# Flamingo block with a mixture of experts: the first stage rebuilt by chunks, with x also loaded transposed and the first norm folded into weights and bias

## What was changed

The host gives x a second time, transposed. The values are a product of the weights with this raw transposed x: the mean is taken out by subtracting each weight column's mean from the weights, and dots and norms are taken of `values + deviation * bias`, which is the value vector times its row's deviation (the cosine doesn't see that factor). The first `normalise`, `transpose1` and `lead` are gone. Inverse text norms and deviations of a chunk are transposed into rows, stored to memory and loaded back to all partitions by DMA, in place of the diagonals. VectorE scales the dots and adds them to x itself; ScalarE normalises the sum. Text, statistics and loads run a few chunks ahead. The raw routed weights that were loaded early are loaded once the router's scores of all chunks are done. The loops of the stage are unrolled.

```diff
 SyncE
-            for i in range(4):
-                sp.dma_start(CTX[0:KT, :, i * q:(i + 1) * q], ctx_k[:, :, i * q:(i + 1) * q]).then_inc(ld_ctx[i], 16)
...
+            load_ctx(0)
+            load_x(0)
...
+            load_xt(0)
+            load_ctx(1)
+            load_x(1)
+            load_ctx(2)
+            load_xt(1)
+            load_x(2)
+            load_ctx(3)
+            load_xt(2)
+            load_x(3)
...
-            sp.wait_ge(t_mm, NC)
-            for m in range(EARLY):
-                load_raw(m)
...
             sp.wait_ge(r_mm, NC)
-            for m in range(EARLY, LATE):
+            for m in range(LATE):
                 load_raw(m)
 GpSimd
-            def diagonal(c, first=False):
...
-            def add_attention(c):
...
+            def broadcast_scales(c):
+                pool.wait_ge(sct, c + 1)
+                pool.dma_start(scales[c:c + 1, :].rearrange("o (r q) -> (o r) q", q=P), SCT[:, c % 2, :])\
+                    .then_inc(st_sc, 16)
+                pool.wait_ge(st_sc, (c + 1) * 16)
+                if c >= 3:
+                    pool.wait_ge(cos_done, (c - 2) * 2)
+                pool.dma_start(BC[c % 3].rearrange("p a n -> p (a n)"), scales[c, :].partition_broadcast(P))\
+                    .then_inc(ld_bc[c % 3], 16)
+            for c in range(3):
+                broadcast_scales(c)
+            for c in range(NC):
+                cut(c)
+                if c + 3 < NC:
+                    broadcast_scales(c + 3)
 ScalarE
+            def value_squares(c):
+                act.wait_ge(vt, c + 1)
+                if c >= 1:
+                    act.wait_ge(n_mm, c)
+                act.activation(SQV, VT[c % 2], ACT.Square).then_inc(v_sqr, 1)
...
+            def normalise2(c):
+                act.wait_ge(nmr_ready, c + 1)
...
+                for k in range(TPC):
+                    t = c * TPC + k
+                    last = act.activation(XL2[:, k, :], X[:, t, :], ACT.Identity, bias=nmr[:, t:t + 1],
+                                          scale=rs2[:, t:t + 1])
+                last.then_inc(xl2, 1)
...
+            for c in range(NC):
+                if c >= 1:
+                    lag(c - 1)
+                if c + 2 < NC:
+                    scale_rows(c + 2)
+                if c == 1:
+                    act.wait_ge(ld_shared, 48)
+                for n in PIECES[c]:
+                    weights_hi(n)
+                deviation2(c)
+                if c + 3 < NC:
+                    deviation1(c + 3)
+                    text_norms(c + 3)
+                if c + 1 < NC:
+                    value_squares(c + 1)
+                normalise2(c)
+                if c + 4 < NC:
+                    text(c + 4)
+                if c + 1 < NC:
+                    value_norms(c + 1)
 VectorE
+            def biased_values(c):
+                dve.wait_ge(v_mm, c + 1)
+                dve.wait_ge(ld_bc[c % 3], (c // 3 + 1) * 16)
...
+                dve.scalar_tensor_tensor(out=VT[c % 2], in0=BC[c % 3][:, 1, :], scalar=bvc[:, :], in1=bank[5][:, :],
+                                         op0=ALU.mult, op1=ALU.add).then_inc(vt, 1)
...
             def attend(c):
...
+                        last = dve.scalar_tensor_tensor(out=W[:, 2 * u + i, :], in0=BC[c % 3][:, 0, u * S:(u + 1) * S],
+                                                        scalar=cap[:, t:t + 1], in1=bank[u][:, i * D:(i + 1) * D],
                                                         op0=ALU.min, op1=ALU.mult)
                     last.then_inc(cos_done, 1)
+                for u in range(2):
+                    dve.wait_ge(cos_done, c * 2 + (u + 1))
+                    for i in range(2):
+                        t = c * TPC + 2 * u + i
+                        last = dve.scalar_tensor_tensor(out=X[:, t, :], in0=W[:, 2 * u + i, :], scalar=rvt[:, t:t + 1],
+                                                        in1=X[:, t, :], op0=ALU.mult, op1=ALU.add)
+                    last.then_inc(added, 1)
...
+            statistics1(3)
+            text_scales(2)
+            for c in range(NC):
+                value_scales(c)
                 attend(c)
...
                 statistics2(c)
+                if c + 1 < NC:
+                    biased_values(c + 1)
+                scales2(c)
+                if c + 3 < NC:
+                    text_scales(c + 3)
+                for n in PIECES[c]:
+                    weights_lo(n)
+                if c + 4 < NC:
+                    statistics1(c + 4)
```

More of the change, by code:

```diff
@@ L62, in flamingo_block @@
     xtd = nc.dram_tensor("xtd", (NC * P, 2 * KD * CW), F16, kind="Internal").ap()
+    scales = nc.dram_tensor("scales", (NC, 2 * CW), F32, kind="Internal").ap()
     slot_token = nc.dram_tensor("slot_token", (P * NBLK, 1), I32, kind="Internal").ap()
@@ L143, in flamingo_block, with ring, of @@
         SHST = arena([WSH])
[L144 to L148, removed]
-        SQV = arena([CW])
-        M = arena([TPC, D])
-        DG = arena([TPC, P])
+        def ring(n, shape):
+            return [arena(shape) for _ in range(n)]
+        CTX = ring(4, [2, CW])
+        XT = ring(3, [KD, CW])
+        TT = ring(5, [CW])
+        SQT = ring(2, [CW])
+        BC = ring(3, [2, CW])
+        VT = ring(2, [CW])
+        SQV = arena([CW])
+        W = arena([TPC, D])
+        st1 = arena([NT, 6])
+        st2 = arena([NT, 6])
+        mv1 = arena([NT, 2])
+        mv2 = arena([NT, 2])
+        SC = arena([NC, 2 * TPC])
+        rstd1, tn, vn, rv, rvt, cap, sd2, rs2, nmr = [arena([NT]) for _ in range(9)]
         SLOT = 2 * WE
-        arena_at[0] = E * SLOT - 2 * 2 * TOK
-        CTX_FROM = -(-arena_at[0] // SLOT)
-        CTX = arena([2, TOK])
+        def of(c):
+            return slice(c * TPC, (c + 1) * TPC)
         stage_f = STAGE[:, :, :].rearrange("p a b -> p (a b)")
@@ L212, in flamingo_block @@
         ld_ctx = [sem(f"ld_ctx{i}") for i in range(4)]
-        ld_x = [sem(f"ld_x{i}") for i in range(4)]
+        ld_xt = [sem(f"ld_xt{i}") for i in range(3)]
+        ld_x = [sem(f"ld_x{i}") for i in range(NC)]
         ld_shared = sem("ld_shared")
@@ L226, in flamingo_block @@
         tgs_done = sem("tgs_done")
+        own_small = sem("own_small")
+        mean_mm = sem("mean_mm")
+        wv_ready = sem("wv_ready")
+        eps_ready = sem("eps_ready")
         t_mm = sem("t_mm")
@@ L232, in flamingo_block @@
         rt_ready = sem("rt_ready")
-        ve1_ready = sem("ve1_ready")
+        ag1 = sem("ag1")
         sd1_ready = sem("sd1_ready")
[L235 to L239, removed]
+        sc_t = sem("sc_t")
+        sct = sem("sct")
+        st_sc = sem("st_sc")
+        ld_bc = [sem(f"ld_bc{i}") for i in range(3)]
         v_mm = sem("v_mm")
+        vt = sem("vt")
         v_sqr = sem("v_sqr")
-        v_sq = sem("v_sq")
-        dg = sem("dg")
-        rb = sem("rb")
         n_mm = sem("n_mm")
         vn_sq = sem("vn_sq")
-        rv_own = sem("rv_own")
-        rv_ready = sem("rv_ready")
-        m_ready = sem("m_ready")
         dot = sem("dot")
@@ L252, in flamingo_block @@
         cos_done = sem("cos_done")
[L253 to L256, removed]
+        ag2 = sem("ag2")
         sd2_ready = sem("sd2_ready")
+        nmr_ready = sem("nmr_ready")
         xl2 = sem("xl2")
@@ L558, in deviation1 @@
[L558 to L569, removed]
@@ L586, in scales @@
-            def scales(c, first=False):
-                act.wait_ge(rv_ready, c + 1)
-                act.wait_ge(rb, c + 1)
-                for u in range(2):
-                    if not first:
-                        act.wait_ge(added, c * 2 + (u - 1))
-                    for i in range(2):
-                        last = act.activation(M[:, 2 * u + i, :], bank[6][:, u * D:(u + 1) * D], ACT.Copy,
-                                              scale=rv[:, 2 * u + i:2 * u + i + 1])
-                    last.then_inc(m_ready, 1)
@@ L597, in lag, with text_norms, deviation1 @@
-            def lag(c, first=False):
+                act.activation(SQT[c % 2], bank[6][:, :], ACT.Square, bias=btc[:, :]).then_inc(t_sq, 1)
+                if c + 4 < NC:
+                    act.dma_start(CTX[c % 4][0:KT], ctx_k[:, :, (c + 4) * CW:(c + 5) * CW]).then_inc(ld_ctx[c % 4], 16)
+            def text_norms(c):
+                act.wait_ge(t_norm, c + 1)
+                act.activation(tn[:, of(c)], bank[2][:, 0:TPC], ACT.Sqrt).then_inc(t_sqrt, 1)
+            def deviation1(c):
+                act.wait_ge(ag1, c + 1)
+                if c == 0:
+                    act.wait_ge(eps_ready, 1)
+                act.activation(SC[:, c, TPC:2 * TPC], mv1[:, of(c), 1], ACT.Sqrt, bias=eps[:, :]).then_inc(sd1_ready, 1)
@@ L598, in lag @@
+            def lag(c):
                 for u in range(2):
                     act.wait_ge(t2, c * 2 + (u + 1))
-                    if u == 0 and not first:
+                    if u == 0 and c >= 1:
                         act.wait_ge(r_mm, c)
```

(236 more changed lines are left out.)

287 lines of the change are left out of this document (82 added, 205 removed).

## The program it belongs to

```python
# x (16, 256, 256), ctx (16, 256, 192), all f32; 4096 tokens, width 256, head width 128
def xattn(xn, ctx, Wv, bv, Wt, bt):
    v = einsum('bsd,hd->bsh', xn, Wv) + bv
    t = einsum('bsd,hd->bsh', ctx, Wt) + bt
    dots = einsum('bih,bjh->bij', v, t)
    denom = maximum(norm(v)[:, :, None] * norm(t)[:, None, :], 1e-8)
    return dots / denom                                  # 256 x 256 per batch, added to x
x = x + tanh(g_xattn) * xattn(layernorm(x), ctx, Wv, bv, Wt, bt)
x = x + tanh(g_ffn) * ffn(layernorm(x), ...)
# ffn: one shared SwiGLU expert (hidden 1024) for every token, and of 16 routed
# experts (hidden 256) the two with the highest sigmoid(x @ router_w) + bias
```

## Baseline

| | before |
|---|---|
| median of three runs | 597.19 us |
| the profiled execution's own time | 595.58 us |
| its span | 593.8 us |
| TensorE busy | 549.9 us (93%) |
| VectorE busy | 381.4 us (64%) |
| ScalarE busy | 251.0 us (42%) |
| GpSimd busy | 277.6 us (47%) |
| DMA moved | 69.97 MB |

### Profiler output for the unedited kernel

How to read it: one execution, slowest core, us unless ns; L and a number is a source line. 1 busy time by engine, 2 the same in 40 slices (tenths; PEclk the granted TensorE clock), 3 DMA queues, 4 the chain that set the end, 5 groups by cost and what they waited for, 6 DMA issues and landing times.

```text
span 593.8 us, 11216 instructions
## 1 busy us (share of the span) xinstructions
PE 549.9 (93%) x3334; PEld 356.7 (60%) x3334; DVE 381.4 (64%) x874; ACT 251.0 (42%) x546; POOL 277.6 (47%) x269
## 2 busy tenths in 40 slices
PE   4988898999999999918999999999999999999996
PEld 2666666764556665505666666666666565556554
DVE  2559988868887777614655666556655456655666
ACT  2655665763236556512334433344333232333332
POOL 1025455544357777855433343334430275742670
PEclk9998897999999999967999999999999999999999
DMA  8994242339332201013333333333442133370442
GB/s 222 292 371 146 106 173 74 118 132 288 120 92 72 88 2 37 0 38 89 108 107 113 117 111 107 111 115 113 107 112 76 56 91 107 100 247 19 125 139 74
DMA packets 52384, 69.97 MB, mean 118 GB/s; under 512 B 8256, under 2 KB 44416, under 8 KB 52336
## 3 DMA queue, kind: packets, MB, share of 16 engines
q1 hardware_dynamic: 42816, 48.41, 25.1%
q0 software_dynamic: 8944, 18.83, 11.9%
q10 hardware_dynamic: 576, 2.10, 1.1%
HBM read 46.30 MB, written 23.01 MB: 117 GB/s over the span
## 4 chain that ended last, share of the span: by engine, by line
PE 55%; POOL 16%; DVE 13%; issue 7%; DMA 4%; ACT 2%; SPq 2%; DVEq 0%; ACTq 0%; POOLq 0%
PE bank L1432 17%; PE bank L1349 14%; POOL slot_token L502 12%; PE bank L1452 9%; PE bank L1370 8%; PE bank L1421 3%; PE bank L1441 3%; POOL X L466 3%; DMA X<-in_x 3%; DVE st L828 2%; DVE WR L800 1%; SPq L337 1%; DVE WS L855 1%; DVE WR L818 1%; DVE STAGE L847 1%
## 5 line engine op out<-in xcount | busy, mean ns | idle before, releaser
L1349 PE MATMUL bank<-XTC,WS 128*128 128x512 f16 x768 | 176.2, 379 | 0.0
L519 POOL DMA_INDIRECT ROWS<-xrow,idx x79 | 74.9, 949 | 107.2 <-PE bank L1421 101.9
L1349 PEld LDWEIGHTS bank<-XTC,WS 128*128 128x128 f16 x768 | 75.1, 98 | 77.0
L1432 PE MATMUL bank<-WR,XTB 128*128 x474 | 115.6, 380 | 0.0
L1370 PE MATMUL bank<-WS,GS 128*128 128x256 f16 x768 | 95.6, 275 | 4.8 <-POOL GS L485 2.2
L536 POOL DMA_INDIRECT ROWS<-yrow,posi x64 | 64.4, 1007 | 68.9 <-DVE X L1028 29.1
L1370 PEld LDWEIGHTS bank<-WS,GS 128*128 128x128 f16 x768 | 73.7, 99 | 31.4 <-DVE GS L1044 9.2
L502 POOL DMA_INDIRECT slot_token<-tokid,sloti x64 | 75.0, 1172 | 23.6 <-issue 19.2
L1114 DVE SCALAR_TENSOR_TENSOR G<-bank,SIL 128x256 f32<-128x256 f32 x79 | 33.6, 425 | 75.2 <-ACT SIL L724 75.2
L724 ACT ACTIVATE SIL<-bank 128x256 f32<-128x256 f32 x79 | 30.3, 383 | 113.5 <-PE bank L1432 113.5
L1038 DVE SCALAR_TENSOR_TENSOR G<-bank,SIL 128x512 f32<-128x512 f32 x63 | 43.5, 690 | 50.9 <-ACT SIL L668 50.8
(11 more groups left out here) (143 smaller groups left out, 682.5 us busy)
## 6 DMA issues: line engine op xcount, KB each, us to landing
yrow<-ROWS SPq DMA_DIRECT2D x79, 128.0 KB, 1.9
WR<-in_routed_w SPq DMA_DIRECT2D x39, 256.0 KB, 5.9
X<-in_x SPq DMA_DIRECT2D x4, 1024.0 KB, 13.1
xrow<-STAGE SPq DMA_DIRECT2D x8, 512.0 KB, 2.9
xtd<-STAGE SPq DMA_DIRECT2D x8, 512.0 KB, 2.6
out<-X SPq DMA_DIRECT2D x7, 512.0 KB, 5.0
WR<-in_ctx_t SPq DMA_DIRECT2D x4, 768.0 KB, 11.1
WR<-in_shared_w SPq DMA_DIRECT2D x3, 1024.0 KB, 17.1
```

What stands on the lines that cost most here:

```text
L519: pool.indirect_dma_start(out=XG[:, u, :], out_offset=None, in_=xrow, in_offset=bass.IndirectOffsetOnAxis(ap=idx[:, b:b + 1].bitcast(U32), ...
L1349: last = pe.matmul(acc[:, :], WS[:, wx, at:at + P], XTC[:, u, xx, k, :], start=(k == 0 and m == 0), stop=(k == KD - 1 and m == 2))
L1432: last = pe.matmul(bank[u][:, :], XTB[:, u, xx, k, :], w, start=(k == 0 and m == 0), stop=(k == KD - 1 and m == 2))
```

## On the chip

Change in run time: +0.98%.

The changed kernel takes 604.12 us (median of 14 runs, 602.54 to 608.18), against 598.44 us for the kernel before in its 14 runs. The ratio is 1.0098, interval 1.0068 to 1.0129: slower by 1.0%, some 6 us. The forecast was 585 us, within 575 to 596.

What follows compares the result with a forecast made beforehand. The first stage was taken as bound by the load of x, then by VectorE's pace. An earlier lead-in (12 us) plus pace (3), less 3 for stalls, gave a 12 us gain: 585 us, range 575 to 596.

Steps and rivals of the forecast that it cites:

- VectorE sets the pace, with 10.7 us of work in the early chunks: First stage, first four chunks: VectorE's passes bound the pace, estimated at 10.7 us a chunk in place of 10.8.
- In the last four chunks a loop through values, squares and norms on ScalarE and back holds the turn near 10 us: First stage, last four chunks: less work, but this loop holds them near 10 us; whole pace gains only 2 to 4 us.
- The first product comes near 30 us, 12 us earlier: Lead-in: 5.1 MB of loads land near 21 us, two dependent DMAs follow, first product near 30 us instead of 42.34.
- Stalls on broadcasts and on the shared weights cost 3 us: First stage: 3 us taken off the summed gain for stalls on broadcasts and the wait on the shared weights.
- It ends slower if the scales' way through memory comes out at more than the pace, some 13 us a chunk: then 601 us: First stage, losing case: scales delayed behind saturated load queues and GpSimd's cut, 13 us a chunk, 601 us; slower given 0.09.
- The tail from the last product to the last normalised tile stays about 7.3 us: End of the first stage: time from last product to last normalised tile stays about 7.3 us.
- Everything later shifts with the stage, and the routed weights that are loaded later still come in time: Routing, scatter and routed blocks shift with the first stage's end; routed weights loaded behind the router arrive well before first use.

## Review

### Why the prediction was wrong

The main cause of the slowdown is the order of TensorE's program. Each chunk's dot products stand behind the transposes of the chunk before, which wait for ScalarE's normalisation of the sum. Thereby every turn (from one chunk's product of dots and inverse norms on VectorE to the next chunk's) runs serially through VectorE, ScalarE and TensorE, at 12.4 us a chunk (128.01 - 41.10 over seven) in place of 10.8. With only the dot products put ahead of the transposes the kernel took 0.9964 of the time of before (0.9921 to 1.0007), against 1.0098 for the change as it was: 6 to 8 us come back (5.7 by the medians, about 8 by the ratios), about the whole loss, and the last three intervals between products fall from 37.7 to 32.2 us.

- *VectorE sets the pace, with 10.7 us of work in the early chunks.* The sum of the work was about right: one early turn without a wait for the products took 10.49 us (53.84 to 64.33). But VectorE set the pace only there; over the stage it stood idle 17.3 us ahead of the products. The forecast put the seven turns at 72.8 us in all (four of 10.7, three of 10); they took 86.9.
- *In the last four chunks a loop through values, squares and norms on ScalarE and back holds the turn near 10 us.* This step failed. That there is a loop was right, but its members were taken from the data: the values, their norm, the product. The loop that runs is given by TensorE's program, and it holds two members more, ScalarE's normalisation (2.7 us from the biased values' end at 96.60 us to the transposes' start at 99.27, of which 0.6 are the squares) and the transposes (1.97 us), before dot products of 3.43 us. The last three intervals took 12.6 us each in the mean. With the dot products ahead of the transposes the last two turns took 10.0 us each, the forecast size, but in part by luck: that loop runs through TensorE's products for the norms and the dot products, which took 3.45 us at the lower clock, and not through the norms on ScalarE.
- *The first product comes near 30 us, 12 us earlier.* This step failed too: it came at 41.10 us against 42.34, so nothing was left to pay for the pace. The loads that the first product needs did get fewer, but two dependent transfers were put in behind them: the 4 KB store of the scales took 6.67 us and their broadcast 7.97 us, with DMA share at 1.07 of the engines. Then the bias pass, squares, norms and dot products took another 6.8 us to the first product, at a granted clock of 0.50, the lower of TensorE's two levels (1.2 GHz). The forecast had 9 us from the loads to the first product; from the start of the store it took 21.9. With the later bulk loads held back the first product came at 34.72 us. A kernel with the changed kernel's start had it at 37.69, so about 3 of the missing 11 us are those loads; the first store still took 6.22 us without them. A part is TensorE's order again: the text product of the second chunk stands ahead of the first chunk's text norms, which the store needs; their squares were ready at 10.91 us, and they started at 15.86. By the trace at most some 3 us hang on that (an estimate: the deviations, which the store needs too, were ready at 14.25 us); no run moved it. The Trainium skill, in Trainium Kernel Development and Optimization, Key Constraints, says that DMAs issued from the queues of SyncE, ScalarE and GpSimd all run on the same 16 DMA engines and interleave. The trace agrees: the store has GpSimd's queue to itself and still takes 6.67 us.
- *Stalls on broadcasts and on the shared weights cost 3 us.* No such cost shows: between 40 and 136 us the trace lists no engine's wait for either, except GpSimd's own between a store and its broadcast.
- *It ends slower if the scales' way through memory comes out at more than the pace, some 13 us a chunk: then 601 us.* The sizes were nearly those of the turn and of the time, but that is luck, for the mechanism was another: only one bias pass, the first, waited for a broadcast (8.4 us). In the later chunks the broadcasts came in time.
- *The tail from the last product to the last normalised tile stays about 7.3 us.* It took 8.4 us (128.01 to 136.42); the four normalisations took 2.07 us on ScalarE, 1.38 on VectorE before. From there to the first scatter it was 44.7 us against 43.3, so 2.6 us were lost behind the last product, and 2.5 to 3.6 us in all kernels with the change. Why the second part grew stays open.
- *Everything later shifts with the stage, and the routed weights that are loaded later still come in time.* This held: from the first scatter to the end it is 425.3 us before and 424.6 after, and between 423.9 and 426.2 in all kernels that were run.
- *TensorE's clock* was in no term. In the late turns it stood at 0.50 while the transposes and most of the dot products ran; eight transposes then took 1.97 us and eight dot products up to 3.62 us, against 1.10 and 1.89 in a stretch at 1.00. Three of these falls came behind idle time of TensorE (at 98, 112 and 122 us), the one at 85 us did not. With extra products in the last three turns the mean clock stood at 0.89 to 0.97 and the three intervals took 35.1 us in place of 37.7, but the ratio stayed at 1.0095. In that kernel and the changed one, which have the same order in the loop, the three turns in which both steps took these shorter times lasted 10.5 to 10.9 us and the other eleven 12.1 to 13.6. So the clock shares in the length of the turn: the order puts the two steps into the loop, and the clock sets how long they are. That the order is the larger lever rests on the late turns of 10.0 us, in which the dot products took 3.58 and 3.66 us, too. No run held the clock up throughout.

What stays open: with the dot products first and the loads held back the kernel took 0.9966 of the time of before, some 10 us above the forecast. The traces put this on the start at 35.97 us and on the turns up to the fifth, where TensorE does the text of later chunks within the loop and VectorE's addition is held up by GpSimd (below). With the dot products first three turns had such an addition, 1.87 us longer each; by estimate that is 5.6 of the 7.1 us by which the seven intervals, 79.9 us, exceed the forecast's 72.8. The forecast, which moved this addition to VectorE, had no term for it. No run took these apart.

### What to carry to other kernels

Before giving a loop of several engines a pace, write down each engine's program in order and look for what stands in front of the step that the loop needs, even where the data don't ask for it; an in-order engine turns that into a dependence. Work that only has to be done some time (here the transposes for a later stage) goes behind work that the next turn waits for. To see whether a clock holds a loop, read the durations of the loop's own steps: the mean clock of a stretch rose to 0.89 here while the steps in part still ran at the lower level. A small transfer put on the critical path early in a kernel costs what the loads in flight make of it, here 6.67 us for 4 KB, and not the 2.3 us that the eight such stores of the kernel took in the median.

### What the runs showed of the hardware

VectorE's addition of two SBUF operands (L817) took 1.67 us for four tiles when it ran alone and up to 3.54 us when GpSimd's subtraction for the f16 parts (L451) ran at the same time. VectorE and GpSimd in the timeline of after (start us, length us, engine, line):

```profile
55.56 1.67 DVE L817 SCALAR_TENSOR_TENSOR X<-WR,X 128x256 f32<-128x256 f32 x4
...
65.92 3.21 DVE L817 SCALAR_TENSOR_TENSOR X<-WR,X 128x256 f32<-128x256 f32 x4
```

```profile
53.50 2.13 POOL L451 TENSOR_TENSOR STAGE<-STAGE 128x1024 f16<-128x1024 f32 x1 [2.32 <-ACT STAGE L599]
...
65.54 2.12 POOL L451 TENSOR_TENSOR STAGE<-STAGE 128x1024 f16<-128x1024 f32 x1 [5.96 <-ACT STAGE L599]
```

The first addition meets a subtraction for 0.07 us only (that one ends at 55.63 us), the second is overlapped from 65.92 to 67.66 us and takes 1.54 us longer. With the dot products first, three of eight additions met one and took 3.54 us. The Trainium skill, in SBUF — State Buffer, Who interferes with whom, says that a VectorE instruction with two SBUF inputs contends with a GpSimd instruction that reads SBUF, and that the port pair they share is an exclusive lock, so that the order of issue decides who is blocked. The trace agrees in size, for the subtraction had started first: the delay of 1.54 us is about the overlap of 1.74 us. The products from PSUM (L809) just before have one SBUF tensor and took 1.66 us for four tiles with no subtraction beside them (at 73.35 us with the dot products first) and 1.69 us at 77.96 us of after, beside a subtraction from 77.58 to 79.70 us.
